# Graph attention with the neighbour index on partitions, and masks added by accumulating DMAs

**Trace summary.** One profiled execution on the slowest core, in us unless ns is written; L12 is line 12 of the kernel. 1 busy time (PEld: TensorE's weight loads), 2 busy tenths in 40 slices (PEclk: granted clock), 3 DMA queues, 4 the chain that ended last, 5 costly groups with the idle time before them and its releaser, 6 DMA issues.

```text
span 868.4 us, 15073 instructions
## 1 busy us (share of the span) xinstructions
PE 835.0 (96%) x4822; PEld 713.2 (82%) x4822; DVE 760.0 (88%) x1044; ACT 629.7 (73%) x999; POOL 72.1 (8%) x72
## 2 busy tenths in 40 slices
PE   5999999999999999999999949999999999999996
PEld 4788888887888888888888828888888888888885
DVE  4999999989879888888878999999999999999921
ACT  5788888866565665656565648788888888888883
POOL 0000000000010000000000010111111111111211
PEclk9999999999999999999999979999999999999999
DMA  8999999995887878888886232111211122111100
GB/s 331 416 415 417 416 416 416 410 356 193 291 284 269 314 272 280 270 308 278 281 297 220 72 124 70 49 62 62 62 60 63 61 75 69 60 60 61 36 12 25
DMA packets 59224, 178.81 MB, mean 206 GB/s; under 512 B 4018, under 2 KB 29012, under 8 KB 50996
## 3 DMA queue, kind: packets, MB, share of 16 engines
q1 hardware_dynamic: 56720, 172.11, 53.9%
q0 software_dynamic: 2128, 6.16, 2.3%
q10 hardware_dynamic: 340, 0.08, 0.0%
HBM read 157.37 MB, written 20.97 MB: 205 GB/s over the span
## 4 chain that ended last, share of the span: by engine, by line
PE 93%; DVE 3%; DMA 1%; ACT 1%; issue 1%; POOLq 0%; ACTq 0%; SPq 0%; DVEq 0%
PE ps L482 26%; PE ps L359 20%; PE ps L394 19%; PE ps L506 13%; PE ps L452 12%; DVE work L879 1%; DMA work<-in_adj 1%; PE ps L420 1%; PE ps L415 1%; DVE mask L808 1%; DVE adjT_low L714 1%; DVE split_low L714 0%; PE ps L492 0%; PE ps L377 0%; DMA mask<-mask_dram 0%
## 5 line engine op out<-in xcount | busy, mean ns | idle before, releaser
L482 PE MATMUL ps<-turned,values 128*128 128x256 f32 x1024 | 262.9, 380 | 0.0
L624 ACT ACTIVATE adjT_high<-ps 128x512 fp32r<-128x512 f32 x256 | 152.8, 598 | 121.8 <-PE ps L452 120.2
L714 DVE TENSOR_TENSOR adjT_low<-ps,adjT_high 128x512 fp32r<-128x512 f32 x256 | 170.8, 685 | 40.8 <-ACT adjT_high L624 39.8
L482 PEld LDWEIGHTS ps<-turned,values 128*128 128x128 f32 x1024 | 174.8, 190 | 13.3
L669 ACT ACTIVATE turned<-ps 128x512 f32<-128x512 f32 x256 | 144.4, 592 | 50.6 <-PE ps L506 48.9
L714 DVE TENSOR_TENSOR split_low<-work,split_high 128x1024 fp32r<-128x1024 f32 x128 | 156.2, 1225 | 18.4 <-ACT split_high L549 7.4
L549 ACT ACTIVATE split_high<-work 128x1024 fp32r<-128x1024 f32 x128 | 135.3, 1061 | 35.7 <-PE ps L359 28.4
L452 PEld LDWEIGHTS ps<-ident,work 128*128 128x128 f32 x1024 | 126.5, 140 | 32.6 <-issue 3.7
L452 PE MATMUL ps<-ident,work 128*128 128x128 f32 x1024 | 152.8, 272 | 0.0
L394 PE MATMUL ps<-adjT_high,split_high 128*128 128x512 f32 x256 | 121.5, 475 | 0.6 <-DVE adjT_low L714 0.5
L359 PE MATMUL ps<-split_high,adjT_high 128*128 128x512 f32 x256 | 101.1, 395 | 11.0 <-DVE split_low L714 11.0
(11 more groups left out here) (84 smaller groups left out, 940.5 us busy)
## 6 DMA issues: line engine op xcount, KB each, us to landing
work<-in_adj SPq DMA_DIRECT2D x64, 1024.0 KB, 10.8
work<-in_adj SPq DMA_DIRECT2D x32, 2048.0 KB, 9.2
mask_dram<-mask SPq DMA_DIRECT2D x32, 512.0 KB, 3.3
mask<-mask_dram SPq DMA_DIRECT2D x32, 512.0 KB, 3.3
x_rows<-in_x SPq DMA_DIRECT2D x32, 64.0 KB, 7.9
x_rows<-in_x SPq DMA_DIRECT2D x8, 256.0 KB, 9.5
x_dram<-x_rows POOLq DMA_DIRECT2D x8, 256.0 KB, 2.8
x_rows<-x_dram POOLq DMA_DIRECT2D x16, 128.0 KB, 2.5
```

The lines of the kernel that those rows point to most:

```text
L482: mm = nc.tensor.matmul(ps[:, 4 + slot % 2, :PW], values[:, 2 * k + i, :], turned[:, k % 4, i * PW:(i + 1) * PW], start=(k == 0 and i == 0 ...
L624: nc.scalar.activation(adjT_high[:, k % 4, :], ps[:, k % 4, :], ACT.Copy)\
L714: return nc.vector.tensor_tensor(low, whole, high.bitcast(fp32), ALU.subtract)
```

**Timings so far.**

| what | before |
|---|---|
| median of 3 runs (lowest to highest) | 870.5 us (869.47 to 870.85) |
| profiled execution, its own time | 870.12 us |
| its span | 868.4 us |
| busy: TensorE / its weight loads | 835.0 / 713.2 us |
| busy: VectorE / ScalarE / GpSimd | 760.0 / 629.7 / 72.1 us |
| DMA | 178.81 MB, mean 206 GB/s |
| chain that ended last | PE 93%, DVE 3%, DMA 1%, ACT 1%, issue 1% |

**Task.**

```python
coefs = jnp.exp(-evals * t_eff)[:, None]
x = _layernorm(x + adj @ (coefs * (adj.T @ x)))      # first layer, einsums written as products
Wh = x @ W
e = jax.nn.leaky_relu((Wh @ a[:128])[:, None] + (Wh @ a[128:])[None, :], 0.2)
e = jnp.where((adj > 0) | jnp.eye(N, dtype=bool), e, NEG_INF)
out = _layernorm(x + jax.nn.softmax(e, axis=1) @ Wh)  # second layer
```

**Patch.** Attention is done in 4 chunks of 1024 rows. A score tile has 128 neighbours on its partitions and a chunk's 1024 rows along it, so that TensorE takes the exponentials as they lie, 512 columns to a product. Since leaky ReLU rises, a row's maximum is that of its nearest neighbour: VectorE finds the largest open destination term from the int8 mask ("pens", `take_nearest`, 128 passes of 1024), partly during the back product; TensorE turns and spreads it, and a `shift` for each row stands in PSUM. A lift is then one pass, by VectorE, or in chunks 1 to 3 by GpSimd for every third tile (two passes). An accumulating DMA of GpSimd adds the int8 mask (1 where closed) to two tiles of float32 scores at a time. The row sum comes out of the product through a column of ones among the values. In the back product the mask is made from the turned high part, by ScalarE for the even steps (one pass) and GpSimd for the odd ones (two); the high part's buffers wait for that. Chunk 0 begins with a shift of the neighbours known by then, and its first 20 tiles are rescaled later.

```diff
@@ GpSimd
+            def close_mask(g, k):
...
+                nc.gpsimd.tensor_scalar(clipped, adjT_high[:, k % 4, :].bitcast(fp32), TINY, 0.0, ALU.min, ALU.max)\
+                    .then_inc(clipped_made, 1)
+                pool.wait_ge(clipped_made, (g * TILES + k + 1) // 2)
+                nc.gpsimd.tensor_scalar(mask[:, batch % MASKS, first:first + GW], clipped, -1.0 / TINY, 1.0,
+                                        ALU.mult, ALU.add).then_inc(masks_pool, 1)
...
+            def lift(c, t):
...
+                nc.gpsimd.tensor_scalar(score_tile(t), slope_src[:, c * CHUNK:(c + 1) * CHUNK], slope_dst[:, t:t + 1],
+                                        -FAR, ALU.min, ALU.max).then_inc(bent, 1)
+                pool.wait_ge(bent, n + 1)
+                nc.gpsimd.tensor_tensor(halves(score_tile(t)), halves(score_tile(t)), shift_rows[:, c % 2, :, :],
+                                        ALU.add)\
+                    .then_inc(lifted_pool, 1)
...
+            def add_mask(c, j):
...
+                pool.dma_start(score_pair(j), mask_dram[j, c, :, :, :].rearrange("p i n -> p (i n)"),
+                               accum_op=ALU.add).then_inc(mask_added[j], 16)
@@ TensorE
+            def attend(c, t):
+                pe.wait_ge(probs_ready, c * TILES + t + 1)
...
+                for b in range(2):
+                    mm = nc.tensor.matmul(ps[:, bank + b, :], values[:, t, :],
+                                          score_tile(t)[:, b * GW:(b + 1) * GW],
+                                          start=(t in starts), stop=(t in stops))
+                mm.then_inc(probs_used, 1)
@@ ScalarE
+            def close_mask(g, k):
...
+                nc.scalar.activation(mask[:, batch % MASKS, first:first + GW], adjT_high[:, k % 4, :].bitcast(fp32),
+                                     ACT.Relu, bias=1.0, scale=-1.0 / TINY).then_inc(masks_scalar, 1)
+            def exponent(c, t):
+                act.wait_ge(mask_added[t // 2], 16 * (c + 1))
+                nc.scalar.activation(score_tile(t), score_tile(t), ACT.Exp, bias=bias_dst[:, t:t + 1], scale=-SCALE)\
+                    .then_inc(probs_ready, 1)
...
                     act.wait_ge(adjT_psum, g * TILES + k + 1)
...
                         act.wait_ge(adjT_used, g * TILES + k - 3)
+                        if k % 2 == 1:
+                            act.wait_ge(masks_pool, (g * TILES + k - 3) // 2)
@@ VectorE
-                made = nc.vector.tensor_scalar(mask[:, s % MASKS, cols], work[:, s, cols], 0.0, MASKED,
-                                               ALU.is_le, ALU.mult)
...
+            def lift(c, t):
+                if c > 0:
+                    dve.wait_ge(probs_used, (c - 1) * TILES + t + 1)
...
+                dve.wait_ge(shift_made, 1 if early else c + 2)
+                nc.vector.scalar_tensor_tensor(
+                    halves(score_tile(t)), halves(slope_src[:, c * CHUNK:(c + 1) * CHUNK]), slope_dst[:, t:t + 1],
+                    first_shift if early else shift, ALU.min, ALU.add).then_inc(lifted_vector, 1)
...
+            def take_nearest(n, i):
+                c, j = TASKS[n]
+                dve.wait_ge(pens_in[n % PENS], 16 * (n // PENS + 1))
...
+                pen, here = pens[:, n % PENS, i, :], minus_dst[:, 2 * j + i:2 * j + i + 1]
+                rows = nearest[:, c * CHUNK:(c + 1) * CHUNK]
+                if c < JOINED:
+                    taken = nc.vector.scalar_tensor_tensor(rows, pen, here, rows, ALU.add, ALU.min)
...
+            LATE_STEPS = {1: tuple(range(16)) + tuple(range(22, 28)), 2: tuple(range(10))}
+            for c in range(1, CHUNKS):
...
+                for t in range(TILES):
+                    if t not in POOL_TILES:
+                        lift(c, t)
...
+                    if t in LATE_STEPS.get(c, ()):
+                        take_both(n)
+                        n += 1
...
```

More of the change, by code:

```diff
@@ L65, in build @@
     PARTS = 1 + SLOTS
+    CHUNK = 2 * GW
+    CHUNKS = N // CHUNK
+    PAIRS = TILES // 2
+    EARLY = 20
+    PENS = 2
     EPS = 1e-5
     SLOPE = 0.2
-    MASKED = -128.0
-    SCALE = 2.0 ** 46
-    mask_dram = nc.dram_tensor("mask_dram", [N, N], int8, kind="Internal").ap()
+    TINY = 2.0 ** -120
+    SCALE = 2.0 ** 53
+    FAR = 3.0e38
+    POOL_TILES = tuple(t for t in range(TILES) if t % 3 == 2)
+    JOINED = CHUNKS - 1
+    mask_dram = nc.dram_tensor("mask_dram", [PAIRS, CHUNKS, P, 2, CHUNK], int8, kind="Internal").ap()
     x1_dram = nc.dram_tensor("x1_dram", [N, C], fp32, kind="Internal").ap()
@@ L99, in build @@
         filtered = late_rows[:, 3, :].rearrange("p (k c) -> p k c", c=C)
+        with ExitStack() as masks:
+            mask = masks.enter_context(nc.sbuf_tensor("mask", [P, MASKS, N], int8))
+        shift_rows = sb("shift_rows", [P, 2, 2, GW])
         turned = sb("turned", [P, 4, GW])
@@ L111, in build, with score_tile, score_pair, halves @@
         filtered_low = split_low[:, :].rearrange("p (k c) -> p k c", c=C)
-        row_buffer = [[work[:, 0, :], work[:, 1, :]], [work[:, 2, :], work[:, 3, :]],
-                      [late_rows[:, 0, :], late_rows[:, 1, :]], [late_rows[:, 2, :], late_rows[:, 3, :]]]
-        mask = sb("mask", [P, MASKS, N], int8)
+        score_rows = [late_rows[:, 3, :]] + [work[:, s, :] for s in range(SLOTS)] \
+            + [late_rows[:, s, :] for s in range(3)]
+        def score_tile(t):
+            return score_rows[t // 4][:, (t % 4) * CHUNK:(t % 4 + 1) * CHUNK]
+        def score_pair(j):
+            return score_rows[j // 2][:, (j % 2) * 2 * CHUNK:(j % 2 + 1) * 2 * CHUNK]
+        def halves(ap):
+            return ap.rearrange("p (b n) -> p b n", b=2)
         values = sb("values", [P, TILES, C])
-        e_dst = sb("e_dst", [P, N])
-        spectrumT = e_dst
-        slope_e_dst = sb("slope_e_dst", [P, N])
+        slope_src = sb("slope_src", [P, N])
+        nearest = sb("nearest", [P, N])
+        spectrumT = slope_src
+        pens = sb("pens", [P, PENS, 2, CHUNK], int8)
         x_rows = sb("x_rows", [P, G, C])
@@ L143, in build @@
         mean_var = sb("mean_var", [P, G, 2])
[L144 to L151, removed]
+        minus_mean, var, rstd = (sb(n, [P, 2, G]) for n in ("minus_mean", "var", "rstd"))
+        half = sb("half", [P, G])
+        minus_dst = sb("minus_dst", [P, TILES])
+        slope_dst = sb("slope_dst", [P, TILES])
+        bias_dst = sb("bias_dst", [P, TILES])
+        least = sb("least", [P, 2 * G])
+        one_over_sum = sb("one_over_sum", [P, G])
         ps = ctx.enter_context(nc.psum_tensor("ps", [P, BANKS, 512], fp32))
         ROWS_BANK, PROJ_BANK = 6, 7
+        shift = ps[:, 4:6, :]
         weights_in = sem("weights_in")
@@ L177, in build @@
         pieces_used = sem("pieces_used")
[L178 removed]
+        clipped_made = sem("clipped_made")
+        masks_pool = sem("masks_pool")
+        masks_scalar = sem("masks_scalar")
+        diagonal_open = sem("diagonal_open")
         mask_out = [sem(f"mask_out{s}") for s in range(MASKS)]
@@ L190, in build @@
         xg_in = sem("xg_in")
+        x1_in = [sem(f"x1_in{i}") for i in range(2)]
         rows_added = sem("rows_added")
@@ L244, in write_mask, with masks_written, load_pens @@
             def write_mask(g, s):
[L245 to L249, removed]
+                batch = g * SLOTS + s
+                sp.wait_ge(masks_pool, (batch + 1) * (KP // 2))
+                sp.wait_ge(masks_scalar, (batch + 1) * (KP // 2))
+                if s == g // 2:
+                    sp.wait_ge(diagonal_open, g + 1)
+                for i in range(2):
+                    sp.dma_start(mask_dram[s * (KP // 2):(s + 1) * (KP // 2), g // 2, :, i,
+                                           (g % 2) * GW:(g % 2 + 1) * GW].rearrange("j p n -> p j n"),
+                                 mask[:, batch % MASKS, :].rearrange("p (j i n) -> p j i n", i=2, n=GW)[:, :, i, :])\
+                        .then_inc(mask_out[batch % MASKS], 16)
+            def masks_written(g):
+                for b in range(MASKS):
+                    sp.wait_ge(mask_out[b], (g + 1) * SLOTS // MASKS * 32)
+            def load_pens(n):
+                c, j = TASKS[n]
+                if n >= PENS:
+                    sp.wait_ge(nearest_taken, 2 * (n - PENS + 1))
+                sp.dma_start(pens[:, n % PENS, :, :], mask_dram[j, c, :, :, :]).then_inc(pens_in[n % PENS], 16)
             def load_x(g):
@@ L267, in pass_group @@
                         sp.wait_ge(x1_ready, g)
-                        nc.sync.nop().then_inc(seen_sync, 1)
+                        sp.dma_start(rows_of_group(x1_dram, g - 1), x1_rows[:, :, :]).then_inc(x1_out, 16)
                         load_x(g)
[L271 to L278, removed]
@@ L281, in _ @@
[L281 to L294, removed]
@@ L297, in _, with load_many_pens, load_x1 @@
-            sp.wait_ge(x1_ready, GROUPS + PAIRS)
-            sp.dma_start(rows_of_pair(out, PAIRS - 1), x1_rows[:, TWO[1], :]).then_inc(last_out, 16)
```

(272 more changed lines are left out.)

677 lines of the change are left out of this document (287 added, 390 removed).

**After the run.** The kernel now needs 9.4% more time.

The changed kernel takes 951.5 us (950.29 to 955.14, 3 runs): 1.0943 times the kernel before (95% interval 1.0894 to 1.0991), 81 us slower. Its profiled execution has a span of 953.4 us.

The account below looks back on a forecast made before the run. Attention was taken as bound by TensorE and VectorE alike, then paced by VectorE once the turned probabilities went. From 870 us, 53 less in attention plus 10 charged for the back product gave 827 us, between 785 and 890.

Parts of the forecast that it names:

- The products: Attention: the products alone keep about 211 us of the old 336 us, or 53 us for each of four chunks.
- the old pair's 21 us: Attention before the change: 620 matmuls in 100 us, some 130 to a pair, make 21 us a pair.
- the 10 us charged for it: Back product: 10 us added for bunched VectorE passes, ScalarE's sixteen extra copies a group and high-part buffers waiting for GpSimd.
- 60 us gained against 79 lost: Back product, VectorE's busy time: loses 79.1 us of mask making, gains 42 nearest passes and 8 lifts, 60 us.
- VectorE then sets the pace: Attention: with the turned probabilities gone, VectorE's lifts and nearest passes, about 1.2 us each, were to bound the chunks.
- 63, 90, 60 and 55 us for the chunks: Attention, chunks 0 to 3: VectorE's lifts and passes set the first three times, TensorE the last, 55 us.
- 15 to fill and drain: Attention: 15 us added to the four chunks' times for filling and draining, giving about 283 us.
- The base of the sum: Attention before the change, taken as sixteen pairs, 336 us; the forecast 283 us was set against it as 53 less.
- The rival of the accumulating DMA: Attention: score reads and rewrites take about 100 us a chunk, kernel near 935 us; strongest way to slower (slower: chance 0.24).

**Why the prediction was wrong.**

The forecast was a gain, 827 us instead of 870; the kernel took 951.5.

- **Main cause.** The search for the row maxima costs more than the turned probabilities that it helps to remove. With its loads left out of the back product and its passes cut from 1024 to 16 columns the kernel took 853.7 us, 98 us less than the changed kernel and 0.982 times the kernel before (0.980 to 0.984). 41 us of its price are waits in the back product (910.8 us without those loads), 56 us its passes in the attention (895.4 us with those alone cut).
- **The products: right.** Sharing the old pair's 21 us by busy time gave 53 us of products for a chunk. With the accumulating DMAs left out, the last chunk's products took 56 us from the first to the last, with TensorE never idle.
- **The back product: the step that failed is the 10 us charged for it, with nothing for the loads of the search.** The stage grew by 53 us. The charge was for the bunched passes, ScalarE's copies and the high part's buffers that wait for GpSimd; ScalarE waited for GpSimd 1.6 us in all. VectorE waited 36.5 us for eight loads of pens, which were asked for only 2.3 to 3.7 us before they were needed and stood in the DMA queue behind 2 MB pieces of `adj` and a mask's write. Since VectorE works in order, TensorE waited 32.6 us behind it, and its granted clock averaged 0.95 over the stage. The forecast saw the passes only as busy time (60 us gained against 79 lost) and gave no time to their loads. Without the loads the stage grew by 12 us instead of 53, near the 10 charged; what these 12 consist of was not traced, so that the charge came close may be luck.
- **The attention: the step that failed is "VectorE then sets the pace", a sum of busy times.** 63, 90, 60 and 55 us for the chunks and 15 to fill and drain came to 283; measured were 101.5, 120, 87, 65 and 24, or 398. Of the 115 us between, some 38 are sizes: VectorE was busy 69, 109 and 74 us in the first three chunks (a lift took 1.27 us, a pass 1.28 alone and 2.5 beside GpSimd's additions, not 1.2). 57 are its idle time there, which no busy time shows; the rest is the last chunk, paced by the accumulating DMAs, and the drain. In chunk 0 VectorE sat idle 33 us while the last group's projections, the new shift and the exponentials went round by ScalarE, TensorE and DMAs; that chunk's window shrank by 29 us without the accumulating DMAs. At the next two cuts the first lifts need a shift that needs the whole search of that chunk, and the first exponential then a mask DMA of 6 us: the exponentials pause 11 and 9 us, TensorE's products 7 and 6, without the accumulating DMAs under 2.
- **The base of the sum: also off.** The 283 us, fill and drain included, were set against 336 us without them. From the end of the back product the attention before took 366 us, so the same working would have forecast a larger gain still.
- **The rival of the accumulating DMA: right in kind, too dear.** It was priced at 5.6 us for each DMA, 100 us a chunk and 935 us in all. In the last chunk, where nothing else is in the way, they land 3.7 to 4.0 us apart with the DMA engines 95% busy, and the chunk's products take 72 us instead of 56. Leaving all of them out saves 52 us (899.7 us), the largest part in chunk 0. Even so the kernel is slower than before, so they alone don't explain the result; that 935 us lies near the 951.5 measured is luck. The price came from 373 GB/s, read in a window from 20 to 240 us that was called the spectral product; that product ended at 188 us and moved 413 GB/s until then, which would have made it 5.1 us.
- **GpSimd's share: no gain.** With all lifts on VectorE the kernel took 950.8 us, the same. Eleven of VectorE's 54 passes with two SBUF inputs ran beside an addition of two SBUF operands by GpSimd and took 2.5 us on average; the other 43, and all of them with GpSimd's lifts gone, took 1.28. The Trainium skill says in "GPSIMD Engine Reference", section Key points, that GpSimd shares its SBUF interfaces with VectorE and that instructions of VectorE with two SBUF inputs contend; this trace agrees, and the passes that gather in PSUM, with one SBUF input, stayed at 1.29 us beside GpSimd.

With the search's passes in the attention and the DMAs both left out, the attention took 284 us, 82 less than before: the gain from the turned probabilities was there, and passes (57 us alone) and DMAs (49 us alone) took it back. That these 284 us equal the forecast's 283 is chance, since the forecast had the passes in its sum. How much a better order of the pens' loads would keep was not tried.

**What to carry to other kernels.**

Before adding a load to an engine that works in order, ask what stands behind it in that engine's queue, and what stands ahead of it in the DMA queue: 256 KB behind 2 MB, asked for 3 us before they were needed, held up TensorE, which never reads them. A sum of busy times gives the least that a stage can take; if the stage is cut into chunks whose first step needs a result over the whole chunk, add the round trip at every cut (here 6 to 7 us of TensorE at each of two). Price the preparation of a shortcut (here a maximum for each row, 128 passes) beside what the shortcut removes.

**What the runs showed of the hardware.**

- A DMA that adds 256 KB of int8 to 1 MB of float32 in SBUF took 3.9 us of all 16 DMA engines (64 of them 25.9% of a span of 953.4 us) and landed 3.7 to 4.0 us behind the one before it when they queued. From issue to landing it took 6.6 to 6.9 us in the median and 10 to 14 us where they queued. The counted rate was 259 GB/s there, at 95% busy, where the loads of `adj` in the spectral product reached 413 GB/s (20 to 188 us).
- Waits of TensorE cost the back product more than their length. With ten of them, 32.6 us, behind VectorE it was idle 35 us and busy 280 us from 240 us on, at a granted clock of 0.95; without the loads that caused them idle 4 us and busy 268 us, at 0.99. Right after one wait of 4.55 us the clock was 0.50.
- A VectorE pass of 128x1024 with two SBUF inputs took 1.28 us alone and 2.5 us on average (3.15 at most) beside a GpSimd addition of two SBUF operands; with one of its inputs in PSUM it took 1.29 us beside the same addition.
